# Weight stores and integer loads a beat sooner in the DMA queue of a fused attention and FFN kernel, a scaling in beat 62, the last reciprocals in four transfers

**Profiler page.** How to read it: one execution, slowest core, us unless ns; L and a number is a source line. 1 busy time by engine, 2 the same in 40 slices (tenths; PEclk the granted TensorE clock), 3 DMA queues, 4 the chain that set the end, 5 groups by cost and what they waited for, 6 DMA issues and landing times.

```text
span 694.3 us, 12569 instructions
## 1 busy us (share of the span) xinstructions
PE 660.8 (95%) x3690; PEld 557.0 (80%) x3690; DVE 543.0 (78%) x1345; ACT 456.5 (66%) x1013; POOL 412.4 (59%) x591
## 2 busy tenths in 40 slices
PE   8889997989999999899999998999999988989997
PEld 6778885878888888788888887888888866767886
DVE  6796885898788879997879789978796796545856
ACT  3587884787676667876766668777667676632541
POOL 7967684777665667876666658766665583500000
PEclk9999998999999999999999999999999999999999
DMA  8545434414434332244332332244453514458895
GB/s 277 200 141 203 150 109 144 153 32 139 122 108 123 82 103 77 62 139 122 99 112 83 94 97 52 57 124 146 132 151 94 171 58 122 121 157 278 291 314 198
DMA packets 62531, 94.40 MB, mean 136 GB/s; under 512 B 12032, under 2 KB 24320, under 8 KB 62336
## 3 DMA queue, kind: packets, MB, share of 16 engines
q1 hardware_dynamic: 62464, 93.59, 43.7%
HBM read 59.09 MB, written 25.82 MB: 122 GB/s over the span
## 4 chain that ended last, share of the span: by engine, by line
PE 72%; POOL 8%; DMA 6%; DVE 5%; issue 4%; ACT 3%; SPq 1%; POOLq 0%; DVEq 0%; ACTq 0%
PE bank L1424 22%; PE bank L1321 14%; PE bank L1361 8%; PE bank L1400 7%; PE bank L1382 5%; PE bank L1450 4%; PE bank L1449 4%; PE bank L1346 4%; PE bank L1333 4%; POOL rr L607 3%; POOL pp L627 2%; DMA rdb<-rd_dram 1%; DMA hf_raw<-hf_dram 1%; DVE pp L1039 1%; DVE bank L1061 1%
## 5 line engine op out<-in xcount | busy, mean ns | idle before, releaser
L627 POOL TENSOR_SCALAR_AFFINE_SELECT pp<-pp 128x256 fp32r<-128x256 f32 x256 | 110.1, 442 | 152.0 <-DVE pp L1039 151.7
L1061 DVE CUSTOM_DVE_ANT_0 bank<-bank,msk_w 128x128 f32<-128x128 f32 (+3 forms) x256 | 121.0, 508 | 41.3 <-PE bank L1382 40.8
L1039 DVE TENSOR_TENSOR pp<-pf,pp 128x512 fp32r<-128x512 f32 (+1 forms) x192 | 134.9, 703 | 9.6 <-ACT pp L758 9.5
L757 ACT ACTIVATE pf<-bank 128x512 f32<-128x512 f32 (+1 forms) x192 | 100.6, 524 | 35.4 <-PE bank L1346 32.6
L1321 PE MATMUL bank<-wq,xnt_h 128*128 128x384 f32 x512 | 112.3, 341 | 9.3 <-DVE qn L1019 7.0
L607 POOL TENSOR_TENSOR rr<-ss,half 128x8 f32<-128x8 f32 x64 | 108.1, 1690 | 18.2 <-DVE ss L1007 18.0
L758 ACT ACTIVATE pp<-bank 128x512 fp32r<-128x512 f32 (+1 forms) x192 | 101.0, 526 | 0.0
L1361 PE MATMUL bank<-pp,va 128*65 128x512 f32 (+3 forms) x512 | 98.8, 312 | 2.0 <-POOL pp L627 1.9
L1424 PE MATMUL bank<-xnt_h,wgu 128*128 128x512 f32 x352 | 99.9, 406 | 0.6 <-DVE g L1089 0.5
L1321 PEld LDWEIGHTS bank<-wq,xnt_h 128*128 128x128 f32 x512 | 88.4, 188 | 14.0 <-issue 10.1
L1424 PE MATMUL bank<-xnt_l,wgu 128*128 128x512 f32 x352 | 98.0, 401 | 0.0
(11 more groups left out here) (83 smaller groups left out, 1192.5 us busy)
## 6 DMA issues: line engine op xcount, KB each, us to landing
wgu<-wg_dram SPq DMA_DIRECT2D x66, 256.0 KB, 3.1
hf_dram<-g SPq DMA_DIRECT2D x44, 256.0 KB, 3.2
hf_raw<-hf_dram SPq DMA_DIRECT2D x16, 512.0 KB, 7.5
wg_dram<-wgu SPq DMA_DIRECT2D x22, 256.0 KB, 3.3
xr<-x SPq DMA_DIRECT2D x16, 256.0 KB, 4.3
oh<-oraw SPq DMA_DIRECT2D x64, 64.0 KB, 2.0
ol<-oraw SPq DMA_DIRECT2D x64, 64.0 KB, 2.0
rdb<-rd_dram SPq DMA_DIRECT2D x16, 256.0 KB
```

Source lines behind the costliest of these rows:

```text
L627: op = pool.affine_select(pp[:, :, a:a + P], pp[:, :, a:a + P], [[0, 2], [1, P]], ALU.is_ge, 0.0, base=0, channel_multiplier=-1)
L757: act.activation(pf[:, tile], bank[:, 0:w], ACT.Exp, scale=SCALE)
L1039: dve.tensor_tensor(pl[:, tile], pf[:, tile], ph[:, tile].bitcast(F32), ALU.subtract).then_inc(pl_ok, 1)
L1061: op = dve.tensor_tensor_reduce(bank[:, a * w:(a + 1) * w], bank[:, a * w:(a + 1) * w], msk_w[:, N - w:N], 1.0, -3.0e38, ALU.add, ALU.max, ...
```

**Starting point.**

| what | value |
|---|---|
| time, median of 3 runs | 693.9 us (689.15 to 695.75) |
| profiled execution: its time, its span | 696.0 us, 694.3 us |
| PE (matmul) busy | 660.8 us, 95% |
| DVE (VectorE), ACT (ScalarE), POOL (GpSimd) busy | 78%, 66%, 59% |
| chain that ended last, by engine | PE 72%, POOL 8%, DMA 6%, DVE 5% |
| PE busy and granted clock, 100 to 110 us; 110 to 120 us | 8.05 us, 1.00; 6.74 us, 0.66 |
| PE busy and granted clock, 610 to 620 us; 620 to 630 us | 8.09 us, 0.83; 7.45 us, 0.83 |
| longest wait of PE in the first 60 us | 1.6 us, for the weight subtraction in the fill |
| last gather's two issues on the sync queue, from 610.42 us | 0.51 us and 0.58 us |
| DMA engines busy; moved | 43.7%; 94.40 MB |

**Task.**

```python
xn = layernorm(x)                                   # eps 1e-5, no weights
# attention: 16 heads of 32, causal
q, k, v = split(xn @ w_qkv)
q, k = rope(rmsnorm(q, q_gamma)), rope(rmsnorm(k, k_gamma))
s = softmax(causal(q @ k.T / sqrt(32))) @ v @ w_out
# FFN: int32 weights, W = (wq - 128) * scale[:, None], hidden size 1408
h = silu(xn @ Wgate.T) * (xn @ Wup.T)
g = silu(h @ Wdown.T)
return x + s * g
```

**Change tried.** In batch 0 each half's store to DRAM and the integer load three halves on are issued one beat sooner: the two calls at the start of beat c, for the halves of beat c, become calls in the middle of beat c for those of beat c + 1, the second just ahead of `den_back`; the fill issues two halves more. At the end, the first scaling of a down product is made by VectorE in beat 62, the last group's denominators leave before its last gather, their reciprocals come back in four transfers of one head each, ScalarE evacuates the last attention product first in beat 64, and the splitting of chunks 0, 1, 2 and 7 moves to other places. In the fill one subtraction on VectorE and one gate half on PE come sooner.

```diff
--- before.py
+++ after.py
@@ -235,7 +235,8 @@
         LOAD_WD = {45 + m: m for m in range(MT)}
         LOAD_HF = {53: (0,), 54: (1,), 55: (2,), 57: (3,), 58: (4,), 59: (5,),
                    61: (6, 7), 62: (8,)}
-        SPLIT_HF = {54: (0,), 55: (1,), 56: (2,), 59: (3,), 60: (4,), 61: (5,), 63: (6, 7)}
+        SPLIT_HF = {54: (0,), 55: (1,), 56: (2,), 59: (3,), 60: (4,), 61: (5,), 63: (6,)}
+        LOW_HF = {55: (0,), 57: (1,), 58: (2,), 59: (3,), 60: (4,), 61: (5,), 63: (6,)}
         DOWN_AT = {57: ((0, 0, 4),), 58: ((0, 4, 8),), 59: ((0, 8, MT), (1, 0, 3)), 60: ((1, 3, 8),),
                    61: ((1, 8, MT), (2, 0, 4)), 62: ((2, 4, 8),), 63: ((2, 8, MT),)}
         LATE_SPLIT = {}
@@ -405,8 +406,13 @@
                 wait(sp, on_ok, i)
                 if i == 0:
                     sp.wait_ge(w_lp, 2 + KT)
-                sp.dma_start(rdb[:], rd_dram.rearrange("o (h n) -> (o h) n", h=HG).rearrange(
-                    "h (o n) -> h o n", o=1).to_broadcast([HG, HD, N])).then_inc(rb_in, 16)
+                if i < LAST:
+                    sp.dma_start(rdb[:], rd_dram.rearrange("o (h n) -> (o h) n", h=HG).rearrange(
+                        "h (o n) -> h o n", o=1).to_broadcast([HG, HD, N])).then_inc(rb_in, 16)
+                else:
+                    for h in range(HG):
+                        sp.dma_start(rdb[HD * h:HD * h + HD, :], rd_dram[0:1, h * N:(h + 1) * N].to_broadcast([HD, N])
+                                     ).then_inc(rb_in, 16)
 
             def m0_out(r, c, par):
 
@@ -434,8 +440,6 @@
                     sp.wait_ge(w_lp, 2)
                 if c % 16 == 12 and there(c // 16 + 2, B):
                     load_batch(c // 16 + 2)
-                first_batch(half_at(c, 0))
-                first_batch(half_at(c, 1))
                 next_load(half_at(c - 1, 1))
                 if k == 3 and there(16 * r + c + 4, NB):
                     m0_out(r, c + 4, (c + 4) // 4 % 2)
@@ -449,13 +453,18 @@
                     s_store(r + d, t)
                 if k != 3 and there(16 * r + c - 1, NB):
                     i, h = 4 * r + (c - 1) // 4, (c - 1) % 4
+                    if i == LAST and h == HG - 1:
+                        sp.wait_ge(o_ev, NB)
+                        den_out(i)
                     gather(i, h)
-                    if h == HG - 1:
+                    if h == HG - 1 and i < LAST:
                         den_out(i)
+                first_batch(half_at(c + 1, 0))
                 if k == 1 and there((c - 5) // 4, B * G):
                     den_in((c - 5) // 4)
                 next_load(half_at(c, 0))
                 hidden_store(half_at(c, 0))
+                first_batch(half_at(c + 1, 1))
                 if k == 1 and there((c - 5) // 4, B * G):
                     den_back((c - 5) // 4)
                 if c == 0:
@@ -501,7 +510,9 @@
                     first_batch(qq)
                 hidden_store(1)
                 first_batch(3)
+                first_batch(4)
                 m0_out(0, 3, 0)
+                first_batch(5)
 
             fill()
             run_beats(sp, beat)
@@ -636,7 +647,7 @@
 
             def norm(i):
                 pool.wait_ge(os_ok, i + 1)
-                wait(pool, rb_in, 16 * (i + 1))
+                wait(pool, rb_in, 16 * (i + (HG if i == LAST else 1)))
                 pool.tensor_tensor(on[:], on[:], rdb[:], ALU.mult).then_inc(on_ok, 1)
 
             def beat(r, c):
@@ -866,9 +877,12 @@
                 if c == 8:
 
                     act.wait_ge(w_lp, 2 + 3 * KT)
+                if c == NB:
+                    o_out()
                 if k == 0 and (c - 8) // 4 % 4 != G - 1 and there(4 * r + (c - 8) // 4, B * G):
                     o_high(4 * r + (c - 8) // 4, (c - 8) // 4 % 4)
-                o_out()
+                if c < NB:
+                    o_out()
                 gu_weights(half_at(c + 1, 0))
                 gate(half_at(c, 0))
                 gu_weights(half_at(c + 1, 1))
@@ -946,8 +960,9 @@
             fill()
             run_beats(act, beat)
 
+            high(7)
+            high(8)
             outer(0, 0)
-            high(8)
             outer(0, 1)
             high(9)
             o_high(LAST, G - 1)
@@ -1092,6 +1107,12 @@
             def wd_weights(m):
                 dve.wait_ge(wd_in[m], 16)
                 dve.tensor_scalar(wd[:, m, :], wd_raw[:, m, :], -ZERO, None, ALU.add).then_inc(wd_ok, 1)
+
+            def scaled(b, t, part=0):
+                n, cols = 4 * b + t + part, columns(b, t, part)
+                dve.wait_ge(dn_full, n + 1)
+                wait(dve, g_ok, n - 1 - part)
+                dve.tensor_tensor(yt[:, t % 2, cols], down_bank(t, part)[:, cols], sdb[:, cols], ALU.mult).then_inc(y_ok, 1)
 
             def low(v):
 
@@ -1128,8 +1149,6 @@
                     p_low(j, 0)
                 if rms and k != 3:
                     unit_rms(j + 6, (c + 6) % 2)
-                for v in SPLIT_HF.get(c - 1, ()) if c <= 57 else ():
-                    low(v)
                 for b, t in xt_at(c)[1:]:
                     xt_low(b, t)
                 if mxs:
@@ -1158,8 +1177,11 @@
                     ln_apply(b, t)
                 if c - 2 in LOAD_WD:
                     wd_weights(LOAD_WD[c - 2])
-                for v in SPLIT_HF.get(c, ()) if c > 56 else ():
+                for v in LOW_HF.get(c, ()):
                     low(v)
+                if c == 62:
+                    dve.wait_ge(sd_in, 16)
+                    scaled(0, 0)
 
             def first_v(n):
                 v_low(n, n // 4, n % 4)
@@ -1189,10 +1211,10 @@
                 first_v(1)
                 t_low(0, 0)
                 gated(0)
+                w_low(1, 2)
                 unit_rms(2, 0)
                 first_v(2)
                 rope_sum(1, 1)
-                w_low(1, 2)
                 t_low(1, 1)
                 squares(3, 1)
                 first_v(3)
@@ -1229,12 +1251,6 @@
             run_beats(dve, beat)
 
 
-            def scaled(b, t, part=0):
-                n, cols = 4 * b + t + part, columns(b, t, part)
-                dve.wait_ge(dn_full, n + 1)
-                wait(dve, g_ok, n - 1 - part)
-                dve.tensor_tensor(yt[:, t % 2, cols], down_bank(t, part)[:, cols], sdb[:, cols], ALU.mult).then_inc(y_ok, 1)
-
             def finish(b, t, part=0):
                 n, cols = 4 * b + t + part, columns(b, t, part)
                 s = t % 2
@@ -1245,8 +1261,7 @@
                 dve.wait_ge(sgx_ok, n + 1)
                 dve.tensor_tensor(res[:, s, cols], res[:, s, cols], xs[:, t, 0, cols], ALU.add).then_inc(res_ok, 1)
 
-            dve.wait_ge(sd_in, 16)
-            scaled(0, 0)
+            low(7)
             scaled(0, 1)
             recip(LAST)
             low(8)
@@ -1571,10 +1586,10 @@
                 project(0, 4, 0)
                 project(0, 5, 0)
                 turn(0, 0, 1)
+                gate_half(1)
                 project(0, 4, 1)
                 maxima(0, 0, (0,))
                 turn(0, 1, 0)
-                gate_half(1)
                 turn(0, 1, 1)
                 project(0, 5, 1)
                 turn(0, 2, 0)
```

**Forecast.** PE, busy 95% of the span, was taken as the bound, with time won only where it waits or runs at lower clock. Beat 5 5.5, drain 2.5 and fill 1 us make 9: 693.9 to 685 us, range 679 to 691.

**After the run.** Change in run time: -1.7%.

| what | before | changed |
|---|---|---|
| time, median of 4 runs each | 692.41 us (689.15 to 695.75) | 680.07 us (679.79 to 681.19) |
| ratio, 95% interval | 1 | 0.9827 (0.9804 to 0.985) |
| profiled execution: time, span | 696.0, 694.3 us | 679.9, 678.1 us |
| PE busy | 660.8 us | 654.9 us |
| PE busy and clock, 100 to 110 us | 8.05 us, 1.00 | 9.53 us, 1.00 |

Clocks are TensorE's granted clock as a share of its full speed. The kernel is 12.3 us faster.

A forecast was written before the change was run, and what follows sets the result against it.

The forecast's parts named there:

- the drain: After the beats: the shorter chain to the last normalised group, 1.7 us, plus the broadcast in four transfers, 0.8; sum 2.5 us.
- The late load: Beat 5: integer load issued 2 us sooner, ahead of the reciprocals' broadcast; about 4 of PE's 4.7 us wait back; 5.5 us with clock.
- The clock: Beat 5: eight gate matmuls behind the gap take 3.52 us where 1.87 is usual; 1.65 us of lower clock back.
- The last reciprocals in four transfers: Drain: the 8.83 us broadcast needs three more issues but leaves the later loads behind it; 0.8 us won.
- The first scaling, moved into beat 62: Drain: the down product's 2.5 us wait goes, but alone wins nothing, since PE then waits longer for the last normalised group.
- The chain to the reciprocals: Drain: chunk 7's 1.06 us split and two gather issues, 1.1 us, leave the chain; some lost on VectorE; 1.7 us won.
- The fill: Fill: the earlier weight subtraction and moved gate half fill part of a 1.6 us wait; 1 us won.
- The way to the other side: Stores and loads waiting for ScalarE delay denominators and row maxima; four issues lengthen last chain 2 us; 696 us; over 1% slower 0.05.

**Why the prediction was right in its main step and wrong in the drain.**

The forecast was 685 us with a range of 679 to 691; measured were 680.07 us, 12.3 us less than before where 9 were forecast. The main cause was the forecast one: **the integer weight load of beat 5 was issued too late, TensorE stood 4.7 us for it and then ran at the lower clock (0.50 from 114 to 118 us). With the stores and loads put back in their old place the kernel took 688.23 us (686.45 to 690.27), so this order is worth 8.2 of the 12.3 us, or 6.6 by the two profiles.**

- **The late load: mechanism right, 5.5 us forecast; 7.1 us from the gather of beat 5 to the row maxima of beat 7, and 8.2 us when put back.** I had counted that the load would be issued about 2 us sooner and its wait would mostly go. It was issued 2.2 us sooner relative to the gather ahead of it (1.9 us behind it instead of 4.1). What I undersized is the flight: 6.5 us became at most 2.9. Before, the load stood behind the broadcast of the reciprocals, issued 1.2 us ahead of it; now it goes ahead of it, with only a weight store and the gather just in front. With the order put back it took 6.0 us again. That the broadcast in front is what slows it was not tested by itself, and it is not the only thing that can: in the changed kernel the load issued at 88.86 us, before any broadcast of reciprocals, took 5.3 us.
- **The clock: right in beat 5, left out everywhere else.** The gap was followed by eight matmuls that took 3.52 us together in place of 1.9, at a granted clock of 0.66 on the mean over 110 to 120 us and of 0.50 from 114 to 118 us; without the gap they take 1.93 and the clock is 1.00. The sum counted nothing for the clock behind the other waits. In the kernel before, twelve matmuls of the output projection took 4.58 us right behind TensorE's second wait of the drain (clock 0.50 from 627 to 630 us) and 2.75 us later on, and the eight matmuls behind the wait in the fill took 3.49 us (0.50 from 30 to 32 us); in the changed kernel's profile neither stretch is at the lower clock (1.00 from 20 to 40 and from 580 to 640 us).
- **The last reciprocals in four transfers: forecast 0.8 us, and for the wrong reason; measured 3.0 us.** I had credited the later loads being held behind four issues. With one transfer put back the kernel took 683.06 us. With four transfers in the same order, but each reading its row as 4 x 8 repeats so that it goes over 4 engines instead of 16, the multiply came as late as with one transfer (7.1 us after the first issue, against 4.7), and the kernel took 682.67 us: 2.6 of the 3.0 us were lost. The one transfer had a source of 4 rows outermost. The counts of packets bear the spread out: 60 more small packets for four wide transfers, which is 4 x 16, one for each engine and transfer, instead of 4, and 48 fewer when each is narrow. The busy shares of the 16 DMA engines do too: 26.6% with one transfer in flight alone, 23.0% with the four narrow ones, 69.2% with the four wide ones. What sets the spread is shown for these three forms only: a source of 4 rows, and 32 repeats read as 4 x 8, went over 4 engines; 32 repeats in one dimension, by the count of packets, over 16.
- **The first scaling, moved into beat 62, was put at nothing: the step that failed.** The forecast was that removing TensorE's 2.5 us wait for it wins nothing by itself. That was read from the kernel before, where TensorE waited another 2.5 us for the normalised group afterwards. But the change also brings that group sooner: the multiply starts 4.7 us after the first issue of the reciprocals instead of 8.9, and TensorE's own arrival then counts. With the scaling put back in the drain the kernel took 682.07 us (681.7 to 682.34, all above the changed kernel's runs): in the changed kernel it is worth 2.0 us. With the load order and the four transfers alone added to the kernel before, TensorE still stood 2.7 us for that scaling and only 0.6 us for the group, and the kernel took 684.03 us. By my reading two paths meet at the output projection, and what the edit of one wins depends on how long the other is. The scaling alone in the kernel before was not run, so what it wins there is argued, not shown.
- **The chain to the reciprocals: 1.7 us forecast, seen.** The denominators leave 12.2 us earlier than before where the gather of the head before it was 9.3 us earlier; the reciprocal is 11.0 us earlier, so 1.7 us are kept and 1.1 us are lost, by my reading to VectorE's other work, as forecast. This is from the two profiles; it was not put back by itself.
- **The fill: 1 us forecast, 1.4 us in the profiles**, read at the first gather. The 1.6 us wait for the weight subtraction and the lower clock behind it are gone. With the load order and the four transfers alone added to the kernel before, both are still there and the first gather is 0.3 us earlier, which leaves 1.1 us for the order of VectorE and TensorE.
- **The way to the other side did not come.** In beat 5 the queue does issue the reciprocals' store later behind the gather (2.4 us instead of 1.2), but the multiply that needs them starts 11.9 us after their broadcast is issued and does not wait for it. The four issues of the last reciprocals took 1.73 us, and still the multiply came 4.2 us sooner after the first of them.

That the total came out near is in part luck. Fill and drain were forecast at 3.5 us together, and with only the load order put back the kernel was 4.3 us faster than before; but four transfers forecast at 0.8 us are worth 3.0, and a scaling forecast at nothing is worth 2.0. They do not simply add: the put-backs sum to 8.2 + 3.0 + 2.0 = 13.2 us without the fill, more than the 12.3 us gained. Parts that meet at one matmul would each be counted in full in such a sum, but each of the three figures also has an uncertainty of some 2 us by the intervals of the runs. The moved splits of chunks 0, 1, 2 and 7 and the earlier evacuation in beat 64 were not tried alone.

**What to carry to other kernels.**

In a queue shared by urgent and patient transfers, issue the load that an engine needs soonest ahead of anything that first waits for another round trip, and look for the one place where an irregular beat has pushed it late: one such place cost 7 to 8 us of 692. Look at the outermost dimension of a small, urgent transfer: a broadcast with 4 rows outermost ran, by its packet count and a busy share of 26.6%, on a quarter of the engines, and four transfers of one row each were 2.4 us quicker from issue to use. Count what a wait costs in clock behind it as well as its own length: here 1.65 us of slower matmuls behind a wait of 4.7 us. When a wait looks free because another follows it, ask what it is worth once that other is gone, and change both.

**What the runs showed of the hardware.**

- The spread over the DMA engines can be read from the packet count, with no record by engine: for transfers of the same bytes it moved by exactly 60 and 48, as it would with one small packet for each engine taking part, and the one broadcast that was in flight alone had four small packets at a busy share of 26.6%. In one run (the load order put back) it was one packet off, 62592 for 62591.
- A 256 KB broadcast over 4 engines let the multiply that waits for it start 5.3 us after its issue with nothing issued behind it, and 7.1 us with loads of 256 to 512 KB issued behind it: here later transfers slowed an earlier one.
- A stop of TensorE of the same length does not always cost the clock. With the scaling put back in the drain it stood 2.6 us and the clock was 0.83 in the stretch of the stop; with the load order and the four transfers alone added to the kernel before, it stood 2.7 us and the clock stayed at 1.00. So too with waits for the normalised group: 1.9 us left the clock at 1.00 (one transfer put back), 2.0 us brought 0.83 (four transfers over 4 engines each). The first row is of the run with the scaling put back, the second of the one with the load order and the four transfers alone (stretch, length, busy times, then PEclk, DMA share, GB/s):

```profile
600.00:610.00 10.00, 7.92 (x28) 6.34 (x29) 5.68 (x7) 4.40 (x6) 1.83 (x2) 0.83 0.53 162
```

```profile
600.00:610.00 10.00, 7.28 (x32) 5.65 (x31) 5.66 (x7) 5.25 (x8) 1.30 (x1) 1.00 0.30 92
```
